# Gathers without an index bound, and no zeroing of the gather buffer, in a sparse graph network kernel

### What is the reference?

```python
h = jnp.maximum(_layernorm(x, axis=-1), 0.0)
# layer 1: maximum over the neighbours, 0 where a node has none
vals = jnp.max(jnp.where(mask[:, :, None], h[None, :, :], neg), axis=1)
x = x + jnp.where(has_nbr[:, None], vals, 0.0)
h = jnp.maximum(_layernorm(x, axis=-1), 0.0)
# layer 2: attention over the neighbours
h = h @ W
e = leaky_relu((h @ a_src)[:, None] + (h @ a_dst)[None, :], 0.2)
valid = (adj > 0) & (h.sum(axis=1) != 0)[None, :]
att = jnp.where(valid, softmax(jnp.where(valid, e, -1e9), axis=1), 0.0)
attention = jnp.where(att >= 1e-4, att, 0.0) * valid.sum(axis=1)[:, None]
attention = jnp.where((att.max(axis=1) > 1e-4)[:, None], attention, 0.0)
x = x + elu(h + attention @ h)
```

### Which lines change?

Padding entries no longer get an index beyond the bound; their index bits are zero, so they name row 0. The gathers and the last gathers carry no bound, and the buffer `G` is not zeroed at the start.

```diff
-        pad = sb("pad", [P, max(CAP)], i32)
...
-            n = step(gp.memset(G[:, :, :], 0.0))
-            gp.wait_ge(pool, n)
...
                     gp.indirect_dma_start(
                         G[:, slot(n) * CH + e, 0:wide], None, src,
                         bass.IndirectOffsetOnAxis(ap=idx[g][:, c * CH + e:c * CH + e + 1], axis=0),
-                        bounds_check=N - 1, oob_is_err=False).then_inc(gath[slot(n)], 16)
+                        ).then_inc(gath[slot(n)], 16)
...
                     gp.indirect_dma_start(
                         A[:, tile, :], None, run[g],
                         bass.IndirectOffsetOnAxis(ap=eidx[g][:, t:t + 1], axis=0),
-                        bounds_check=P * CAP[g], oob_is_err=False).then_inc(ends[l][tile // 4], 16)
+                        ).then_inc(ends[l][tile // 4], 16)
...
-                inc(v.tensor_scalar(pad[:, 0:cap], q_, float(M8), float(2 * N), ALU.is_lt, ALU.mult))
                 done(v.tensor_copy(qi[:, 0:cap], q_))
...
                 done(v.tensor_tensor(idx[g][:, :], idx[g][:, :], qn[:, 0:cap], ALU.bitwise_or))
-                done(v.tensor_tensor(idx[g][:, :], idx[g][:, :], pad[:, 0:cap], ALU.add))
                 v.sem_inc(queue_ready, 1)
```

### What does the profiler show before the change?

How to read it: one execution, slowest core, us unless ns; L and a number is a source line. 1 busy time by engine, 2 the same in 40 slices (tenths; PEclk the granted TensorE clock), 3 DMA queues, 4 the chain that set the end, 5 groups by cost and what they waited for, 6 DMA issues and landing times.

```text
span 741.0 us, 6905 instructions
## 1 busy us (share of the span) xinstructions
PE 180.8 (24%) x1430; PEld 150.0 (20%) x1430; DVE 495.6 (67%) x1695; ACT 250.4 (34%) x403; POOL 510.9 (69%) x479
## 2 busy tenths in 40 slices
PE   0424568760555500000003574025000000000000
PEld 0324455540444400000003464025000000000000
DVE  8889988999999998802336634874802881750684
ACT  2668856760246400000002341101000790450373
POOL 7300277777777777777777628887777777777774
PEclk9967586675555555555556577557555555555555
DMA  8969959994199823323212461112100461351254
GB/s 322 364 230 411 390 197 415 408 409 180 41 332 417 318 72 130 144 85 107 78 40 75 101 186 44 26 28 56 34 9 15 136 204 46 83 185 33 72 197 115
DMA packets 40728, 124.78 MB, mean 168 GB/s; under 512 B 10587, under 2 KB 23838, under 8 KB 36460
## 3 DMA queue, kind: packets, MB, share of 16 engines
q1 hardware_dynamic: 20438, 96.31, 33.3%
q0 software_dynamic: 14688, 20.64, 11.5%
q10 hardware_dynamic: 5564, 7.44, 2.7%
HBM read 101.73 MB, written 32.28 MB: 181 GB/s over the span
## 4 chain that ended last, share of the span: by engine, by line
DVE 36%; POOL 36%; issue 15%; ACT 4%; DMA 3%; PE 2%; POOLq 1%; ACTq 1%; DVEq 1%
POOL gathered L375 31%; DVE K L814 9%; DVE running L770 8%; POOL arena L389 5%; DVE ps L978 3%; DVE diag L724 2%; DVE Q L923 1%; ACT running L446 1%; PE ps L574 1%; DVE L_rest L801 1%; ACT arena L536 1%; DVE L_rest L925 1%; DVE K L803 1%; DVE qv L843 1%; DVE st L737 1%
## 5 line engine op out<-in xcount | busy, mean ns | idle before, releaser
L375 POOL DMA_INDIRECT gathered<-h_rows,idx x396 | 418.3, 1056 | 190.5 <-issue 118.8
L574 PE MATMUL ps<-diag,arena 128*128 128x128 f16 x1024 | 106.6, 289 | 114.2 <-DVE K L814 53.9
L574 PEld LDWEIGHTS ps<-diag,arena 128*128 128x128 f16 x1024 | 92.7, 134 | 132.2 <-DVE K L814 74.9
L814 DVE MAX8 K<-ps 128x8 f32<-128x256 f32 x248 | 101.4, 424 | 9.1 <-PE ps L574 6.9
L770 DVE SCALAR_TENSOR_TENSOR running<-running,cont,gathered 128x128 f32<-128x128 f32 x217 | 75.8, 349 | 46.5 <-DMA gathered<-h_rows,idx 40.7
L422 ACT ACTIVATE arena<-arena 128x4096 f16<-128x4096 int32 x22 | 79.5, 3612 | 71.6 <-DVEq L828 50.4
L389 POOL DMA_INDIRECT arena<-running,eidx x63 | 68.1, 1080 | 19.2 <-issue 19.2
L536 ACT ACTIVATE arena<-gathered,arena 128x128 f32<-128x128 f32 x176 | 66.4, 400 | 19.3 <-DVEq L1204 15.8
L770 DVE SCALAR_TENSOR_TENSOR running<-running,cont,arena 128x128 f32<-128x128 f32 x173 | 61.0, 353 | 10.4 <-ACT arena L536 4.9
L493 ACT ACTIVATE sd<-mv,epsb 128x4 f32<-128x4 f32 x8 | 2.4, 297 | 159.3 <-DVEq L1085 159.3
L1171 DVE COPY qv<-gathered 128x8 f32<-128x8 f32 (+1 forms) x23 | 3.8, 187 | 76.2 <-DMA gathered<-h_rows,idx 75.9
(11 more groups left out here) (217 smaller groups left out, 449.9 us busy)
## 6 DMA issues: line engine op xcount, KB each, us to landing
arena<-in_adj_t SPq DMA_DIRECT2D x32, 2048.0 KB, 11.4
running<-running SPq DMA_DIRECT2D x38, 512.0 KB, 2.7
gathered<-h_rows,idx POOLq DMA_INDIRECT x396, 2.6
running<-running ACTq DMA_DIRECT2D x10, 512.0 KB, 7.8
h_rows<-arena SPq DMA_DIRECT2D x8, 260.0 KB, 3.3
h_rows<-running ACTq DMA_DIRECT2D x1, 2048.0 KB, 7.7
arena<-in_adj SPq DMA_DIRECT2D x1, 2048.0 KB, 9.9
out<-arena SPq DMA_DIRECT2D x8, 256.0 KB, 2.2
```

The lines of the kernel that those rows point to most:

```text
L375: gp.indirect_dma_start(G[:, slot(n) * CH + e, 0:wide], None, src, bass.IndirectOffsetOnAxis(ap=idx[g][:, c * CH + e:c * CH + e + 1], axis=0),
L574: last = nc.tensor.matmul(ps[0][:, bank, at:at + P], mask[s][:, col:col + P], diag[:, c, :], start=c < 2, stop=c >= 2)
L814: ins = v.max(K[:, t % 2, s * M8:(s + 1) * M8], ps[0][:, s // 2, s % 2 * 2 * P:(s % 2 + 1) * 2 * P])
```

### What were the times without the change?

| | us |
|---|---|
| median of 3 runs | 744.14 (743.94 to 745.65) |
| span of the profiled execution | 741.0 |
| VectorE busy | 495.6 (67%) |
| GpSimd busy | 510.9 (69%) |
| ScalarE busy | 250.4 (34%) |
| TensorE matmul busy | 180.8 (24%) |
| chain that ended last | VectorE 36%, GpSimd 36%, issue 15% |

### What happened to the run time?

The edit saved 1.8% of the run time.

| | before | after |
|---|---|---|
| median | 744.04 us (4 runs) | 730.83 us (4 runs) |
| ratio | | 0.9823, 95% interval 0.9804 to 0.9841 |
| span of the profiled execution | 741.0 us | 729.5 us |
| GpSimd busy | 510.9 us | 469.5 us |
| VectorE busy | 495.6 us | 480.1 us |

The kernel became 13.2 us faster, by the medians. L372 and L386 of the kernel after are the gather and the last gather, which were L375 and L389 before; L721, L734 and L811 are VectorE's diagonal scalings, its statistics and its neighbour search.

What follows compares the result with a forecast made beforehand. It took VectorE, held up beside GpSimd's memset, to bound the start and GpSimd's gather issue to bound the later part. Sum: 744.1 - 3 - 1 + 0.5, about 740.5 us; range 730 to 753.

Steps and rivals of the forecast that it cites:

- the issue pace should hold: GpSimd's gathers: one issued per 1.30 us (0.997 us and a 0.30 us gap), claimed to stay so after the change.
- The memset: Start of kernel: without GpSimd's 12.23 us zeroing, VectorE's scalings shorten and statistics start 4 us earlier; 3 us counted as gained.
- The padding operations: VectorE's queue: dropping the two operations saves about 0.4 us per group, about 1 us for three groups.
- The added traffic: Indirect transfers: about 9.6 MB more, all from row 0; 0.5 us charged for later landing of each group's last gather.
- The way to slower: Last-layer groups' mostly padded last gathers: row 0 serves slowly, one 13 us tail gives about 754 us; chance of slower 0.24.

### Why was the prediction wrong in size?

The forecast was 740.5 us, 3.6 us faster; measured were 730.8 us, 13.2 us faster. The direction was right and most of the gain was missed.

**Main cause.** A gather with an index bound keeps GpSimd busy 52 ns longer than one without: 0.997 against 0.945 us, and there are 459 of them. GpSimd issues them back to back, and their pace sets the time of the second layer. From that layer's first gather to the end the program took 302.6 us before and 286.5 us after. Of these 16.1 us the 52 ns explain 10.8 us (207 transfers). Most of the rest is that gathers which run beside VectorE's operations were stretched less; whether that is the bound's doing is open. With the bounds put back alone, this part took 302.3 us again and the kernel 739.3 us; so the missing bounds are worth about 8.5 to 9 us of the 13.2 in this kernel, and the missing memset 4 to 5. Dropping the bounds can give much more: where the padding was fetched from 128 rows instead of row 0 it gave 30 us (738.1 against 707.7 us). Here the fetches of row 0 took most of that back, as told below.

**The step that failed** is "the issue pace should hold", by which dropping the bound was worth nothing; it took the pace from 1.30 to 1.25 us. The step was argued from gathers with hardly any padding lasting as long as those with nearly all of it. That shows that the time does not depend on how many indices are out of bounds. It says nothing on what the instruction pays for carrying a bound, which it does for valid indices as well. The profile before had a hint: each gather came with a register move of its own on GpSimd's queue (29 ns), which went with the bound. Whether those 52 ns are in reading that register or in comparing was not tried.

The Trainium skill (Perfetto Trace Analysis, "DMA Instruction — SWDGE (GPSIMD)") says that the profiled duration of such a transfer ends when the last descriptor has been generated, not when the data has moved. The trace agrees: gathers with padding from row 0 and from 128 rows, which land in 7.0 and 2.6 us (medians), last 0.945 and 0.944 us.

**The memset** (forecast 3 us): right in its mechanism, a little low in size. The forecast was that without GpSimd's zeroing of the gather buffer VectorE's scalings would be short and all behind them earlier. The diagonal scalings fell from 12.83 to 0.87 us, the statistics started at 10.99 us rather than at 16.33, and the search 5.3 us earlier. The forecast let the search gain 3.9 us at most, as it would have to wait for the end of TensorE's first batch. It does not: it began at 21.58 us, inside that batch (19.67 to 23.26 us). Putting the memset back alone brought the 12.83 us back, with a time of 734.7 us, and so cost about 4 to 5 us. The Trainium skill (SBUF — State Buffer, "Who interferes with whom") says that a GpSimd operation and a VectorE operation in a two-port mode exclude each other for the whole of an instruction; the trace agrees, the scalings ending 0.5 us after the 12.23 us memset and one of the four lasting 12.38 us in the kernel before, though no row tells in which mode they ran.

**The padding operations** (forecast 1 us saved on VectorE): open. Leaving them out, with row 0 fetched instead of skipped and all else as before, gave a ratio of 1.0001. The first gather came 0.4 us earlier there (85.64 against 86.04 us), as forecast for one queue, but nothing of it was left at the second layer; no run takes the operations away without adding the traffic.

**The added traffic** (forecast 0.5 us, for later landings in the second layer): the size of it, 9.6 MB, was right, the price was not. All of it goes to one row, and this row is slow: with as many bytes from 128 rows the kernel took 707.7 us, not 730.8, so the one row costs 23 us in this kernel. In the first layer the fetches of row 0 delay the adjacency loads (15.9 us to landing, not 11.4) and a store that GpSimd waits for (33.5 us to landing, and a wait of 20.3 us). Bound and slow row do not simply add. With bound and row 0 the second layer began at 433.9 us, with bound and spread rows at 434.1; without the bound at 418.8 us with spread rows, but at 443.0 with row 0. So with the bound the slow row cost nothing that shows, and the faster gathers won 15 us in the first layer only in the kernel with spread rows; here they lost 9. With the bound the same store landed in 18.9 us and GpSimd did not wait for it.

**The way to slower** that the forecast named, a slow row, exists. It was sought in the mostly padded gathers at the end of the last layer's groups, which would land at half the issue pace and cost 13 us. It is not there: the last gather of the second layer landed in 3.04 us, not 2.40, and the second layer is as long with row 0 (286.5 us) as with spread rows (286.2 us). It bites in the first layer, where the adjacency loads use the same transfer engines.

The measured 730.8 us lies close to the forecast's lower end of 730 us, and that is partly luck. Two effects of opposite sign were missed: the 30 us that the bound is worth where no single row is slow, and the 23 us that the one row takes back.

### What carries over to other kernels?

Where a queue of small indirect transfers sets the time, ask what each of them carries, such as a bound and its register move, and not only what it does with its data: here 52 ns were paid 459 times. Where padding must be fetched, try letting each partition name a row of its own, not all the same; here that was worth 23 us. And when a change makes one chain faster, ask which chain stands right behind it: in this kernel the slow row cost nothing that could be measured as long as the gathers were slow.

### What did the runs show of the hardware?

- An indirect gather of 128 rows kept GpSimd busy for 0.997 us with a bound and 0.945 us without, whatever share of it was padding and whichever rows it named; the gap before it was 0.30 us in both.
- By an estimate from the queue's shares, fetches of one single row took about 0.14 us of transfer-engine time each, against 0.03 us for as many from 128 rows (33.7% and 16.8% of the engines' time for the same 30.29 MB). Beside them a 0.5 MB store took up to 33.5 us to land and single gathers up to 69.0 us; with the 128 rows the longest gather took 12.0 us.
- With the faster gathers and row 0, the first layer ended 9.1 us later than with slower gathers. In a second pair, with the memset in place, it was 5.9 us (444.9 against 439.0 us). GpSimd met the store of running values before it had landed: issued at 287 us in both kernels, it took 33.5 us with the faster gathers and 18.9 us with the slower ones. How the order of transfers in the queues makes this delay was not tried.
- Last gathers beside VectorE's final operations were stretched to 1.50 us in the kernels with the bound (five or six over 1.2 us among the last 31) and hardly ever in those without (none or one). Whether this is the bound's doing or a matter of how the two engines' rhythms meet is open.
